# Two-layer graph network on 8 cores: the row maxima enter the transposed scores through free rows of the masked queries, and DVE adds the first norm's residual from a token-major copy of x

## The chip, the cores and the metric

One Trainium2 chip, all 8 of its cores. Each core computes 4 of the 32 graphs and talks to no other core. The time is device microseconds of the slowest core, the median of several executions. A profiled execution leaves a trace of each core; all rows below are of its slowest core, core 3, unless a row names another. The engines are PE (TensorE, the matmuls), PEld (its weight loads), DVE (VectorE), ACT (ScalarE), POOL (GpSimd) and SP, whose queue issues the transfers. Each runs its own list of instructions in order and waits for others through semaphores.

## The reference

For each graph, 256 nodes with 128 features, and a 256 x 256 matrix `adj` of 0 and 1. Two layers follow each other.

```python
# layer 0: attention with a value matrix for each edge code r, 8 heads of 16
q, k = heads(x @ Wq + bq), heads(x @ Wk + bk)
attn = softmax(q @ k.T / 4)                                   # over all 256 keys
out  = sum_r (attn * (adj == r)) @ heads(x @ Wv[r] + bv[r])
x1   = layer_norm(x + out @ Wo + bo)                          # the "first norm"
x2   = layer_norm(x1 + gelu(x1 @ W1 + b1) @ W2 + b2)
# layer 1: two graph attention hops, then a feed-forward block
for W, a in hops:
    Wh  = h @ W
    att = softmax(where(adj > 0, leaky_relu(Wh @ a1 + (Wh @ a2).T), -9e15), axis=1)
    h   = att @ Wh
x3   = layer_norm(x2 + h)
y    = layer_norm(x3 + relu(x3 @ w_ff1 + b1) @ w_ff2 + b2)
```

Everything is float32.

## The kernel before

The four graphs of a core (`b` = 0 to 3 in the code) go through the same steps, interleaved. Every engine's order of work is written out by hand, as a list of calls in `program` and a few calls ahead of it; nothing is scheduled by the tools. So the time depends on which call stands behind which on each engine.

**Scores, twice.** The softmax needs the maximum of each query's row. So PE first computes `scores(b, c)` (queries on partitions, `c` one of two halves of 128), DVE reduces each to row maxima (`reduce_max`, four for each graph, over 128 x 1024 elements each), and then PE computes the scores again, transposed (`scores_t`, keys on partitions), with the negative maximum already added, so that ACT can take the exponential straight from PSUM (`exp_unit`, four for each graph). A 32-row strip of the array holds two heads of 16 features. The queries are kept twice in `heads_qk`: copy 0 with the odd heads' rows zero, copy 1 with the even heads' rows zero. Keys stand in `heads_qk[:, 2]`, unmasked. In each strip of each query copy, 16 rows are therefore zero.

**The way of the maxima.** POOL splits the maxima into two bf16 parts (`split_max`), PE turns them into rows (`turn_max`, two bf16 transposes), ACT copies them to SBUF (`max_copy`), and in `scores_t` eight 16-bit matmuls with a selector `sel` (line 482) add them onto the eight float32 ones (line 478).

**The rest of layer 0.** DVE masks each exponential by the edge code (`mask`), PE multiplies by the values (`values`), DVE spreads the denominators (`spread_denominators`), ACT inverts them with a logarithm and an exponential (`inverse_denominators`), DVE multiplies (`normalize`). `attention_sum` then gathers the first norm's input in one PSUM tile: `go_around(b, 0)` puts x itself there by two transposes against the identity (line 536), one 16-bit matmul adds the bias (line 540), four matmuls add `mixed @ Wo` (line 556). DVE takes mean and variance (`statistics`), ACT the inverse deviation, DVE normalizes (`norm`), PE turns the result (`turn`) and ACT keeps it (`keep_turned`). Then follow `hidden` and `ff_sum`, and layer 1 (`front`, `front_wh`, `edges_in`, `edges`, `exps`, `weigh`, `back`).

**Three shared pairs of PSUM banks.** `SETS` lists the 16 sets of scores in the order in which they take these pairs. Each set has two units (half a set, one pair), and unit `at` may start once unit `at - 3` has been emptied, by a `reduce_max` or an `exp_unit`. So PE can run ahead of DVE and ACT by less than two sets.

**The start.** After seven matmuls on constants (`keep_busy`), `project_part` makes queries and keys of graph 0; ACT keeps the queries (`keep_q`), DVE the keys (`keep_k`). `keep_qk` on ACT does both for the others. `count_odd` and `take_signs` on ACT read all of `adj`; the first makes the `flag` on which PE and DVE branch into `program`.

## Time and profile before

| | |
|---|---|
| median of 3 executions | 120.94 us (120.49 to 121.13) |
| the profiled execution: its own time | 120.65 us |
| its span, slowest core (cores: 117.3 to 118.9) | 118.9 us |
| PE busy | 107.7 us, 91% |
| DVE busy | 89.7 us, 75% |
| ACT busy | 81.0 us, 68% |
| POOL busy | 11.7 us, 10% |

The time of an execution lies 1.75 us above the span of its slowest core. Busy shares are of the span. A busy PE is not a PE at its best rate: its matmuls overlap, and a matmul's duration covers what it waits inside the array; what a run of matmuls costs is read from the chain of work that ended last, where each piece stands with the time that it added.

### The profile page before, as it was taken

The numbers are of one execution on the slowest core, as the hardware profiler recorded it, in microseconds if no ns is written. First come the engines' busy times: TensorE is split into PE (matmuls) and PEld (weight loads), VectorE is DVE, ScalarE is ACT, GpSimd is POOL, SyncE is SP. The second block draws the span as 40 slices with busy tenths as digits, with TensorE's granted clock in tenths as the row PEclk, the third lists the DMA queues.
The fourth block names the chain that finished last, engine by engine and source line by source line (L and its number), as shares of the span: only waits on it lengthen the run. The fifth ranks groups of instructions, "written<-read, shape, count | busy, mean of one in ns | idle before, by whom it ended". The sixth has DMA issues, their size and how long they took to land.

```text
span 118.9 us, 2659 instructions; the slowest of 8 cores (117.3 to 118.9 us)
## 1 busy us (share of the span) xinstructions
PE 107.7 (91%) x1028; PEld 81.7 (69%) x1028; DVE 89.7 (75%) x246; ACT 81.0 (68%) x179; POOL 11.7 (10%) x32
## 2 busy tenths in 40 slices
PE   6999889989999999999999999999998999999900
PEld 6865465645675558657694877898867979989800
DVE  4129996999789977997994694577897868676760
ACT  4164834771395659967799959996899879278410
POOL 7179702000100001000000000000000000000000
PEclk9999999999999999999999999999999999999995
DMA  3899950000000000000000000000000000001111
GB/s 94 175 294 282 307 134 6 0 0 6 0 0 6 3 0 0 6 0 8 0 0 6 0 0 0 0 0 6 0 3 0 0 0 3 6 0 44 50 68 32
DMA packets 2422, 4.56 MB, mean 38 GB/s; under 512 B 227, under 2 KB 1766, under 8 KB 2278
## 3 DMA queue, kind: packets, MB, share of 16 engines
q1 hardware_dynamic: 2406, 4.34, 13.1%
q8 instruction: 10, 0.16, 0.6%
q14 instruction: 6, 0.05, 0.1%
HBM read 3.82 MB, written 0.52 MB: 37 GB/s over the span
## 4 chain that ended last, share of the span: by engine, by line
PE 60%; ACT 19%; DVE 13%; issue 3%; DVEq 0%
PE bank L496 9%; PE pair L478 6%; PE pair L454 6%; DVE row_max L693 5%; PE pair L588 5%; ACT hid L348 4%; PE pair L575 4%; PE bank L588 3%; PE bank L397 3%; PE bank L575 3%; ACT v_base L361 3%; ACT probs L308 3%; ACT hid L355 3%; PE pair L620 3%; DVE probs_one L711 3%
## 5 line engine op out<-in xcount | busy, mean ns | idle before, releaser
L711 DVE SCALAR_TENSOR_TENSOR probs_one<-adj_in,probs 128x1024 f32<-128x1024 int32 x16 | 19.3, 1218 | 2.8 <-ACT probs L308 2.8
L693 DVE TENSOR_REDUCE row_max<-pair 128x4 f32<-128x1024 f32 x16 | 19.1, 1218 | 2.4 <-PE pair L454 2.3
L308 ACT ACTIVATE probs<-pair 128x1024 f32<-128x1024 f32 x16 | 15.9, 1021 | 4.9 <-PE pair L482 4.9
L575 PE MATMUL pair<-heads_qk,w_late 128*128 128x256 f32 x48 | 12.1, 382 | 0.2 <-ACT heads_qk L327 0.2
L588 PE MATMUL pair<-w_late,hid 128*128 128x128 f32 x96 | 12.0, 275 | 0.0
L588 PEld LDWEIGHTS pair<-w_late,hid 128*128 128x128 f32 x96 | 11.4, 192 | 0.1
L348 ACT ACTIVATE hid<-pair,first 128x256 f32<-128x256 f32 x24 | 10.1, 488 | 1.8 <-PE pair L575 1.8
L454 PE MATMUL pair<-heads_qk 32*128 32x256 f32 x128 | 9.2, 399 | 1.6 <-DVE row_max L693 1.4
L478 PE MATMUL pair<-heads_qk 32*128 32x256 f32 x128 | 10.1, 400 | 0.4 <-ACT probs L308 0.2
L496 PE MATMUL bank<-probs,v_base 128*32 128x256 f32 x128 | 10.1, 387 | 0.0
L496 PE MATMUL bank<-probs_one,v_one 128*16 128x256 f32 x128 | 9.9, 379 | 0.0
L575 PEld LDWEIGHTS pair<-heads_qk,w_late 128*128 128x128 f32 x48 | 8.6, 190 | 1.2 <-ACT heads_qk L327 0.4
L454 PEld LDWEIGHTS pair<-heads_qk 32*128 32x128 f32 x128 | 6.0, 184 | 4.7 <-issue 2.4
L786 DVE BATCH_NORM_STATS2 stat<-pair 128x6 f32<-128x128 f32 x24 | 5.9, 287 | 3.7 <-PE pair L588 1.5
L361 ACT ACTIVATE v_base<-hid,neg_top 128x256 f32<-128x256 f32 x16 | 8.0, 504 | 0.5 <-DVE neg_top L840 0.5
L319 ACT ACTIVATE inv_std<-mean_var,eps 128x2 f32<-128x2 f32 x16 | 4.7, 292 | 5.1 <-DVE mean_var L790 4.8
L835 DVE SCALAR_TENSOR_TENSOR hid<-hid 128x256 f32<-128x256 f32 x16 | 6.1, 421 | 2.1 <-ACT hid L355 2.1
L478 PEld LDWEIGHTS pair<-heads_qk 32*128 32x128 f32 x128 | 5.3, 184 | 3.4 <-issue 2.0
L797 DVE TENSOR_SCALAR heads_qk<-pair,mean_var,inv_std 128x128 f32<-128x128 f32 x18 | 6.5, 402 | 0.7 <-ACT inv_std L322 0.7
L840 DVE CUSTOM_DVE_ANT_0 hid<-hid,hidden_bias 128x256 f32<-128x256 f32 x16 | 6.1, 420 | 0.0
L301 ACT COPY max_t<-pair 128x256 bf16<-128x256 bf16 x4 | 1.5, 372 | 6.5 <-PE pair L465 6.5
L496 PEld LDWEIGHTS bank<-probs_one,v_one 128*16 128x16 f32 x128 | 3.9, 97 | 2.8
(140 smaller groups left out, 212.6 us busy)
## 6 DMA issues: line engine op xcount, KB each, us to landing
adj_in<-in_adj_t SPq DMA_DIRECT2D x1, 1024.0 KB, 7.7
w_late<-in_w_late SPq DMA_DIRECT2D x1, 768.0 KB, 11.7
w_late<-in_w_late SPq DMA_DIRECT2D x1, 512.0 KB, 9.2
out_t<-result SPq DMA_DIRECT2D x4, 128.0 KB, 2.0
first<-in_first SPq DMA_DIRECT2D x1, 269.0 KB, 2.9
v_weights<-in_v_first SPq DMA_DIRECT2D x1, 256.0 KB, 4.7
x_rest<-in_x_t SPq DMA_DIRECT2D x1, 256.0 KB, 4.4
v_weights<-in_v_rest SPq DMA_DIRECT2D x1, 256.0 KB, 11.2
```

The source lines that it names most:

```text
L308: nc.scalar.activation(probs[:, b % 2, q, :], pair[at % 3][:].rearrange("p g i -> p (g i)"), ACT.Exp).then_inc(exp_done, 1)
L348: nc.scalar.activation(hid[b][:, c, :], (X_BANK, Y_BANK)[half][b][:, at:at + N], (ACT.Gelu, ACT.Relu)[f], bias=cols[:, col:col + 1]).then_ ...
L361: last = nc.scalar.activation(att[b][:, c, :], edge[b][:, c, :], ACT.Exp, scale=-1.0, bias=neg_top[b][:, c:c + 1], accum_out=total[b][:, c ...
L454: last = nc.tensor.matmul(banks[g][:, N * j:N * j + N], heads_qk[b][two, j, 128 * c:128 * c + 128], heads_qk[b][two, 2, :], start=True, st ...
L478: nc.tensor.matmul(banks[g][:, N * j:N * j + N], heads_qk[b][two, 2, 128 * c:128 * c + 128], heads_qk[b][two, j, :], start=True, stop=False)
L496: last = nc.tensor.matmul(PV_BANK[32 * g:32 * g + m, N * grp:N * grp + N], w, rhs, start=group_start, stop=True, skip_group_check=True)
L575: last = nc.tensor.matmul((X_BANK, Y_BANK)[half][b][:, at:at + N], (w1, wf1)[f][:, 128 * c:128 * c + 128], ff_in[b], start=True, stop=True)
L588: last = nc.tensor.matmul(X_BANK[b][:, 128 * t:128 * t + 128], hid[b][:, c, 128 * t:128 * t + 128], (w2, wf2)[f][:, c, :], start=False, st ...
L693: nc.vector.tensor_reduce(row_max[:, b % 2, c, 2 * half:2 * half + 2, :].rearrange("p g j -> p (g j)"), pair[at % 3][:].rearrange("p g (j ...
L711: nc.vector.scalar_tensor_tensor(out=heads(probs_one[:, q, :]), in0=code, scalar=1.0, in1=src, op0=ALU.is_equal, op1=ALU.mult).then_inc(ma ...
L797: last = nc.vector.tensor_scalar(unit[b][:, c, :], token_sum(b, n, c), mean_var[b][:, c, 0:1], inv_std[b][:, c:c + 1], ALU.subtract, ALU.mult)
L835: nc.vector.scalar_tensor_tensor(out=leaky[b][:, c, :], in0=edge[b][:, c, :], scalar=SLOPE, in1=edge[b][:, c, :], op0=ALU.mult, op1=ALU.ma ...
```

## The change

The maxima no longer go through 16-bit parts. `row_max` becomes a float32 tile of 128 columns for each half, with each maximum in a column that will land, once turned, on a free row: row 16 of the strip for the even heads, row 0 for the odd ones. `turn_max` turns it in float32 (`ident` in place of `identb`), and DVE adds the turned rows into the zero rows of the two query copies (`add_max`, two instructions for each graph, on a mask column `COL_TOP`). The keys are now kept twice as well, each copy with the other heads' rows zero and a 1 in the free row (`COL_MINE`, `k_bias`), so that the float32 matmul of queries and keys adds the maximum by itself. `split_max` on POOL, `max_copy` on ACT and the eight matmuls of line 482 in each `scores_t` are gone. `keep_k` and `keep_qk` get one more instruction for each graph.

The first norm's residual no longer goes through PE: x is loaded a second time, token-major (`x_tok`, 512 KB), ahead of the second part of `w_late`. `go_around(b, 0)` keeps only the bias, and `statistics(b, 0)` begins with one DVE addition of the PSUM tile onto `x_tok`; mean, variance and norm then read `x_tok` in SBUF.

The lists of calls of PE, ACT and DVE are written anew from start to end.

```diff
-                nc.scalar.activation(heads_qk[b][:, 2, :], PROJ_BANK[b][:, N:2 * N], ACT.Identity,
-                                     bias=cols[:, COL_QK + 1:COL_QK + 2]).then_inc(qk_ready, 1)
+                for odd in range(2):
+                    last = nc.scalar.activation(heads_qk[b][:, 2 + odd, :], PROJ_BANK[b][:, N:2 * N], ACT.Identity,
+                                                bias=k_bias[:, odd:odd + 1],
+                                                scale=cols[:, COL_MINE + odd:COL_MINE + odd + 1])
+                last.then_inc(qk_ready, 1)
...
-                keep_q(); keep_qk(1); keep_qk(2); keep_qk(3); count_odd(); max_copy(0); exp_unit(0, 0); exp_unit(0, 1)
-                exp_unit(0, 2); take_signs(); exp_unit(0, 3); max_copy(1); exp_unit(1, 0); inverse_denominators(0)
+                keep_q(); keep_qk(1); keep_qk(2); count_odd(); keep_qk(3); take_signs(); exp_unit(0, 0)
+                exp_unit(0, 1); exp_unit(0, 2); exp_unit(0, 3); inverse_denominators(0); keep_prepared()
...
+                def turn_max(b):
+                    pe.wait_ge(s_max, 4 * b + 4)
+                    if b == 0:
+                        pe.wait_ge(const_ready, 2)
+                    pe.wait_ge(*emptied(2 * SETS.index(("T", b, 0)) - 3))
+                    for c in range(NC):
+                        last = nc.tensor.transpose(max_bank(b)[:, 128 * c:128 * c + 128],
+                                                   row_max[:, b % 2, c].rearrange("p g k -> p (g k)"), ident[:])
+                    last.then_inc(maxt_mm, 1)
...
-                            nc.tensor.matmul(banks[g][:, N * j:N * j + N], heads_qk[b][two, 2, 128 * c:128 * c + 128],
-                                             heads_qk[b][two, j, :], start=True, stop=False)
-                        for g in range(4):
-                            two = slice(32 * g, 32 * g + 32)
-                            last = nc.tensor.matmul(banks[g][:, N * j:N * j + N], sel[two, j, :], max_t[b][two, :],
-                                                    start=False, stop=True)
+                                                    heads_qk[b][two, 2 + j, 128 * c:128 * c + 128],
+                                                    heads_qk[b][two, j, :], start=True, stop=True)
...
-                    at = (x_t[b], ff_in[b], hop_first[b], ff_in[b])[n]
-                    for c in range(NC):
+                    at = (None, ff_in[b], hop_first[b], ff_in[b])[n]
+                    for c in range(NC if n > 0 else 0):
...
-                project_part(0); project_part(1); project(1); scores(0, 0); project(2); scores(0, 1); project(3)
+                project_part(0); project_part(1); scores(0, 0); project(1); scores(0, 1); project(2); scores(1, 0)
...
-                    nc.vector.tensor_scalar(heads_qk[0][:, 2, :], FIRST_BANK[1][:, 0:N], cols[:, COL_QK + 1:COL_QK + 2],
-                                            None, ALU.add).then_inc(first_qk, 1)
+                    dve.wait_ge(q_bias_ready, 2)
+                    for odd in range(2):
+                        last = nc.vector.tensor_scalar(heads_qk[0][:, 2 + odd, :], FIRST_BANK[1][:, 0:N],
+                                                       cols[:, COL_MINE + odd:COL_MINE + odd + 1],
+                                                       k_bias[:, odd:odd + 1], ALU.mult, ALU.add)
+                    last.then_inc(first_qk, 1)
...
+                def add_max(b):
+
+                    dve.wait_ge(maxt_mm, b + 1)
+                    for j in range(2):
+                        last = nc.vector.scalar_tensor_tensor(out=heads_qk[b][:, j, :], in0=max_bank(b)[:, 0:N],
+                                                              scalar=cols[:, COL_TOP + j:COL_TOP + j + 1],
+                                                              in1=heads_qk[b][:, j, :], op0=ALU.mult, op1=ALU.add)
+                    last.then_inc(maxt_ready, 1)
...
+                    if n == 0:
+                        if b == 0:
+                            dve.wait_ge(tok_in, 16)
+                        nc.vector.tensor_tensor(x_tok[:, b], SUM_BANK[n][b][:, 0:N].rearrange(
+                            "p (c d) -> p c d", c=NC), x_tok[:, b], ALU.add).then_inc(added, 1)
+                        dve.wait_ge(added, b + 1)
```

**PE at the start.** The list of PE's instructions before, from the constants on (line 397 `keep_busy`, 403 `project_part`, 413 `project`, 454 `scores`):

```order
L397 MATMUL bank<-ones_w 128x128 x7
L403 MATMUL bank<-first 128x256
L403 MATMUL pair<-first 128x256
L413 MATMUL bank<-x_rest,first 128x256 x2
L454 MATMUL pair<-heads_qk 128x256 x8
```

The same place of the change (lines 383, 389, 440 and 399 are those four):

```order
L383 MATMUL bank<-ones_w 128x128 x7
L389 MATMUL bank<-first 128x256
L389 MATMUL pair<-first 128x256
L440 MATMUL pair<-heads_qk 128x256 x8
L399 MATMUL bank<-x_rest,first 128x256 x2
```

The first scores now stand ahead of graph 1's projection, straight behind their own inputs.

**DVE from the keys of graph 0 to the branch.** Before (676 `keep_k`, 693 `reduce_max`, 685 `keep_values`, 699 `check_codes`):

```order
L676 TENSOR_SCALAR heads_qk<-pair,first 128x256
L693 TENSOR_REDUCE row_max<-pair 128x4 x5
L685 TENSOR_TENSOR v_base<-bank,v_weights 128x16x16
L685 TENSOR_TENSOR v_one<-bank,v_weights 128x256
L693 TENSOR_REDUCE row_max<-pair 128x4
L699 TENSOR_SCALAR flag<-bank 128x1
L693 TENSOR_REDUCE row_max<-pair 128x4 x2
L884 TENSOR_LOAD flag
```

And in the change (659 `keep_k`, 680 `reduce_max`, 688 `add_max`, 670 `keep_values`, 695 `check_codes`):

```order
L659 TENSOR_SCALAR heads_qk<-pair,first,k_bias 128x256 x2
L680 TENSOR_REDUCE row_max<-pair 128x4 x7
L688 SCALAR_TENSOR_TENSOR heads_qk<-pair,first,heads_qk 128x256 x2
L670 TENSOR_TENSOR v_base<-bank,v_weights 128x16x16
L670 TENSOR_TENSOR v_one<-bank,v_weights 128x256
L695 TENSOR_SCALAR flag<-bank 128x1
L680 TENSOR_REDUCE row_max<-pair 128x4
L890 TENSOR_LOAD flag
```

Seven reductions run ahead of anything else, and the new `add_max(0)` stands in front of graph 0's values.

**DVE in the middle, around graph 0's denominators.** Before (770 `spread_denominators`, 711 `mask`, 776 `normalize`, 786 and 790 `statistics`), beginning with the second and third reduction of graph 2:

```order
L693 TENSOR_REDUCE row_max<-pair 128x4 x2
L770 STREAM_SHUFFLE denom<-bank 128x512
L693 TENSOR_REDUCE row_max<-pair 128x4
L711 SCALAR_TENSOR_TENSOR probs_one<-adj_in,probs 128x1024
L776 TENSOR_TENSOR mixed<-bank,denom_r 128x512
L711 SCALAR_TENSOR_TENSOR probs_one<-adj_in,probs 128x1024
L786 BN_STATS stat<-bank 128x6 x2
L790 BN_AGGR mean_var<-stat 128x2 x2
```

In the change (766, 688, 772, 680, 707, 784 the new addition onto `x_tok`, 788 and 792):

```order
L680 TENSOR_REDUCE row_max<-pair 128x4 x2
L766 STREAM_SHUFFLE denom<-bank 128x512
L688 SCALAR_TENSOR_TENSOR heads_qk<-pair,first,heads_qk 128x256 x2
L772 TENSOR_TENSOR mixed<-bank,denom_r 128x512
L680 TENSOR_REDUCE row_max<-pair 128x4
L707 SCALAR_TENSOR_TENSOR probs_one<-adj_in,probs 128x1024
L784 TENSOR_TENSOR x_tok<-bank,x_tok 128x256
L788 BN_STATS stat<-x_tok 128x6 x2
L792 BN_AGGR mean_var<-stat 128x2 x2
```

`add_max(1)` comes in behind the shuffle, `normalize(0)` moves ahead of a reduction and a mask, and one mask moves behind the statistics.

## Rows read from the trace of the kernel before

**Rows 1.** Cores: span and mean granted TensorE clock.

```profile
core 3: 118.9 us, clock 0.989
```

**Rows 2.** Busy time by stage: window, length, engines (x instructions), PE clock, DMA share, GB/s.

```profile
8.68:62.31 53.63, 51.11 (x632) 33.72 (x633) 48.62 (x70) 35.95 (x54) 6.99 (x17) 1.00 0.15 43
62.31:89.64 27.33, 26.12 (x199) 20.90 (x197) 19.52 (x85) 24.51 (x67) 0.00 (x0) 1.00 0.01 1
89.64:112.74 23.10, 22.81 (x160) 20.72 (x160) 17.29 (x77) 16.61 (x53) 0.00 (x0) 1.00 0.04 13
```

**Rows 3.** The chain that ended last, by engine.

```profile
PE 60%; ACT 19%; DVE 13%; issue 3%; DVEq 0%
```

**Rows 4.** The same chain in order of time, start: start, length, what.

```profile
6.12 1.42 PE bank L413 x4
7.54 1.12 PE pair L454 x16
8.68 1.24 DVE row_max L693
```

**Rows 5.** DVE's waits from 8.68 to 62.31 us: total, times, longest.

```profile
DVE probs_one L711 <- ACT probs L308: 2.8, 5, 0.9
...
DVE denom L770 <- PE bank L496: 1.1, 2, 0.7
DVE stat L786 <- PE pair L556: 0.7, 1, 0.7
```

**Rows 6.** Groups by form: shapes, count, busy us, mean ns of one, idle before.

```profile
L851 DVE TENSOR_SCALAR v_one<-pair,inv 128x128 f32<-128x128 f32 x12 | 3.7, 347 | 0.2
...
L564 PE MATMUL pair<-ident,heads_qk 128*128 128x128 f32 x18 | 3.4, 279 | 0.1
...
L315 ACT ACTIVATE denom_r<-denom_r 128x512 f32<-128x512 f32 x4 | 2.5, 630 | 0.1
...
L851 DVE TENSOR_SCALAR v_one<-wh_all,inv 128x128 f32<-128x128 f32 x4 | 1.0, 283 | 0.1
```

**Rows 7.** DVE's timeline: start, length, line, operation, tiles, count, idle before.

```profile
6.16 0.48 DVE L676 TENSOR_SCALAR heads_qk<-pair,first 128x256 f32<-128x256 f32 x1 [2.05 <-PE pair L403]
...
14.89 0.41 DVE L685 TENSOR_TENSOR v_base<-bank,v_weights 128x256 f32<-128x256 f32 x1
15.22 0.41 DVE L685 TENSOR_TENSOR v_one<-bank,v_weights 128x256 f32<-128x256 f32 x1
...
20.65 1.23 DVE L711 SCALAR_TENSOR_TENSOR probs_one<-adj_in,probs 128x1024 f32<-128x1024 int32 x1 [0.90 <-ACT probs L308]
```

**Rows 8.** Later pieces of the chain, PE: start, length, what.

```profile
18.82 0.11 PE pair L482 x4
...
43.47 0.11 PE pair L465 x2
...
55.18 0.22 PE pair L536 x2
...
82.98 0.22 PE pair L564 x2
```

**Rows 9.** PE's timeline of the first projection of graph 1, on core 3.

```profile
5.91 1.62 PE L413 MATMUL bank<-x_rest,first 128*128 128x256 f32 x4
```

**Rows 10.** The same on core 0.

```profile
5.02 1.03 PE L413 MATMUL bank<-x_rest,first 128*128 128x256 f32 x4
```

**Rows 11.** ACT's timeline before and around the first exponentials.

```profile
7.58 1.02 ACT L281 ACTIVATE heads_qk<-bank,q_bias,first 128x256 f32<-128x256 f32 x2 [1.17 <-PE bank L413]
8.49 0.47 ACT L284 ACTIVATE heads_qk<-bank,first 128x256 f32<-128x256 f32 x1
...
23.01 1.99 ACT L295 ACTIVATE hidden_bias<-adj_in,mhalf 128x2048 bf16<-128x2048 int32 x1
```

**Rows 12.** PE's timeline, the last `values` of graph 3: start, length.

```profile
65.02 0.61 PE L496 MATMUL bank<-probs_one,v_one 128*16 128x256 f32 x8
```

**Rows 13.** Transfers: KB each, us from issue to landing.

```profile
w_late<-in_w_late SPq DMA_DIRECT2D x1, 512.0 KB, 9.2
```

More of the change, by code:

```diff
@@ L657, in program @@
[L657 to L659 removed]
+                    make_values(2); scores_t(0, 1); make_values(3); scores(2, 0); more_values(more)
+                    values(0, 0, more); values(0, 1, more); values(0, 2, more); scores(2, 1); values(0, 3, more)
@@ L665, in _ @@
+                project(3); scores(1, 1); turn_max(0); make_values(0); sum_odd(); scores_t(0, 0); make_values(1)
                 pe.wait_ge(flag_ready, 1)
@@ L866, in program @@
[L866 to L870 removed]
+                    spread_denominators(0, more); add_max(1); normalize(0); reduce_max(2, 1, 1); mask(1, 0)
```

219 lines of the change are left out of this document (98 added, 121 removed).

## Prediction

> **What bounds the kernel now.** I read the cores first: core 3 has the longest span, 118.9 us [rows 1], and 1.75 us lie around it to the 120.65 us of that execution. My sum is made against this execution; the median of the runs shown, 120.94, lies 0.3 us higher, so the forecast below may come out that much low. The chain that ended last runs over PE for 60% of the span and over DVE for 13% [rows 3]. The windows then show three stages [rows 2]. From the first reduction (8.68 us) to the last mask (62.31 us), PE is busy 51.1 and DVE 48.6 of 53.6 us: two engines are nearly full and wait for each other in turn. From 62.31 to 89.64, ACT is busy 24.5 of 27.3 us and PE 26.1. From 89.64 to its last matmul at 112.74, PE is busy 22.8 of 23.1 us. So what is taken from PE counts in the last stage, and in the first only if DVE doesn't fill up. DVE's 5.0 idle us of the first stage are the reserve: 2.8 us wait for exponentials in five places, 1.1 for the sums of `values` before the shuffle, 0.7 for `attention_sum` [rows 5].
>
> **The start.** Before, the first scores stood behind graph 1's projection (6.12 to 7.54) and took 1.12 us, so the first reduction began at 8.68 [rows 4]. Now they wait only for queries and keys of graph 0. `keep_k` began at 6.16 and took 0.48 us [rows 7]; it becomes two instructions. Two such instructions of 256 columns start 0.33 us apart when each lasts 0.41 [rows 7]; with the longer duration here I take 0.40 between starts, and some 0.05 more for the second pointer operand, so the keys are ready at 7.1, the scores at 8.25 and the first reduction starts at 8.3: a gain of 0.38 us on core 3. `k_bias` adds one tiny instruction in DVE's 2.05 us wait ahead of `keep_k` [rows 7], which hides it; without that cover it would cost a few tenths. On core 0 the projection took 1.03 us, not 1.62 [rows 9, 10], so it gains less, but it isn't the slowest.
>
> **What PE loses and gains.** Four 16-bit matmuls of line 482 add 0.11 us to the chain [rows 8]; there are two such quartets in each of 8 `scores_t`: 16 x 0.11 = 1.8 us off. Two transposes of x add 0.22 us [rows 8], four times: 0.9 us off. `turn_max` turns in float32: two such transposes add 0.22 us where two 16-bit ones added 0.11 [rows 8], so 4 x 0.11 = 0.4 us on. Net 2.3 us off PE.
>
> A float32 transpose lasts 279 ns by itself [rows 6], and two add 0.22 us to the chain, because they overlap. The Trainium skill (TensorE: Matmul & The Clock Gate, Part 4: PE-mode transpose) gives some 275 ns for a transpose inside a kernel, mostly access latency. The trace agrees on the duration. Were that the price of each, an estimate from this page, `turn_max` would cost 4 x (0.55 - 0.11) = 1.8 us instead of 0.4 and the forecast would move to about 121; the row of the chain decides for 0.4.
>
> **What DVE gains.** `add_max` has no row. The nearest are an addition of a PSUM tile and an SBUF tile over 256 columns, 0.41 us, with the next one 0.33 us behind [rows 7], and `keep_k`, 0.48 us over 256 PSUM columns with a per-partition scalar [rows 7]. `add_max` has both an SBUF tensor and such a scalar, so I take the second: 0.40 + 0.40 us of DVE for a pair, 3.2 us for four. The bounds are 2.6 (two starts at 0.33) and 3.9 (two full 0.48, nothing overlapped). Nothing hides it: DVE's queue holds reductions and masks behind it, and PE's `scores_t` waits for it. The addition onto `x_tok` costs 0.42 us and its own wait 0.03, and gives back 0.06 us in each of two `bn_stats` and two `norm` instructions, by 347 against 283 ns for one operation on PSUM and on SBUF [rows 6]: 0.2 us net for each graph, 0 to 0.45 as bounds, of which graphs 0 and 1 fall into the first stage: 0.4. So DVE has 48.6 + 3.6 = 52.2 us there, 51.2 to 53.4 by the bounds.
>
> **What stays idle on DVE.** With the first reduction at 8.3, 52.2 us of work and no idle time, the last mask would end at 60.5 instead of 62.31: so DVE may idle 1.8 us before the stage gets longer. I let 1.6 stay. About 0.4 lies in the first eight reductions: every second one still waits for scores that wait for the reduction two before it. About 0.3 lies ahead of the first mask, which begins near 20.6 as before [rows 7]: ACT now has a fourth copy for each of graphs 1 to 3 (0.46 us each, since two starts lie in the 0.91 us from 7.58 to 8.49) and `take_signs` (1.99 us) ahead of the first exponential [rows 11]. About 0.7 lies ahead of `normalize(0)`, which now has only `add_max(1)` (0.8) between itself and the shuffle, while ACT's logarithm and exponential take some 1.3, 630 ns for the second [rows 6]. The other waits go, because work has come in where they were: exponentials 2 and 3 of graph 0 are no longer 2.0 us apart through `take_signs`, and `add_max` and a reduction stand before the masks that waited. The last mask then ends at 62.1, 0.2 us early.
>
> **The rest.** PE ended graph 3's last `values` at 65.63 [rows 12], 3.3 us behind the last mask, because its own list was full: two calls of `hidden` stood ahead. Now these come behind, and PE, with 1.8 us less in the first stage (1.8 - 0.4 + 0.44), is done with the same set about 0.5 us earlier than before. In the rest PE has 0.44 us less (the transposes of x for graphs 2 and 3, half of 0.9). In the second stage ACT takes `exps(0, 0)` ahead of its table switch, which should let the first hop run earlier; I count 0.2 us. Sum: 0.5 + 0.44 + 0.2 = 1.1 us off 120.65: **119.6 us**. Two moved things cost nothing by my reading. The copy of x (512 KB) goes ahead of the second part of `w_late`; a transfer of that size took 9.2 us to land [rows 13], and its first reader, graph 0's statistics, comes behind its masks, which begin at 20.65 [rows 7]. PE's branch moves ahead of `make_values(2)`, where PE waits for the first exponential to free a bank; the branch has no row, and without that cover it would lie within the chain's issue pieces, 3% of the span in all [rows 3]. POOL only loses work.
>
> **Rivals.**
> *DVE becomes the bound.* The maxima came to PE beside DVE's queue; now they pass through it, in order, behind shuffles and reductions. The place is `add_max(1)`: if the scores of graph 1 come late, ACT's exponentials come late and DVE waits again in front of every mask. It decides where more than 1.8 us of idle time is left in the first stage; with 3.5 us, as much as two thirds of today's, the last mask ends at 64.0, 1.7 us late, and with the 0.6 us that PE gains later the time is 121.8. For it speaks that DVE is at 97% of the stage in my sum; against it, that several of today's waits have work put in their place.
> *The array's lower clock.* On core 3 the four passes of graph 1's projection took 1.62 us, on core 0 1.03 [rows 9, 10]: core 3 still ran part of them at the lower of the two levels (1.2 against 2.4 GHz), though the granted clock reads 1.00. Now PE has nothing to do there from 6.12 to 7.1. If that keeps the lower level through the first scores, these take up to 1.1 us more, all of it ahead of the first reduction, and the slowest core sets the time: 119.6 + 1.1 = 120.7, no change. The Trainium skill (TensorE: Matmul & The Clock Gate, Part 1: The HAM clock gate) says that the array is throttled by default, that activity releases it, and that the moment isn't tied to the kernel's start. By that rule a gap in the first microseconds can put the release off. That the cores rise at different moments agrees; no row here has a gap at that place.
> *The work taken from PE counts in full.* If DVE's waits go entirely, PE is the bound everywhere and the time falls by 2.3 + 0.4: 117.9. For it speaks PE's 60% of the chain; against it, DVE's 52.2 us.
>
> **How the numbers follow.** Forecast, 119.6 (118.6 to 120.2): 0.42. PE in full, 117.9: 0.18. No change by the clock, or because ACT's second stage swallows the 0.5 us, 120.7: 0.21. DVE as bound, 121.8: 0.19. A measurement here tells about 0.5% from no change, 120.3 to 121.5 against the median. Faster: 0.42 + 0.18 and a little of the third, 0.62; within: 0.21; slower: 0.17. The range for 8 in 10 reaches into the rivals on both sides, 117.9 to 121.5.
>
> **What would show it.** Right: first reduction near 8.3 us on the late cores; DVE's work between there and the last mask 52.2 us, idle under 1.8; `add_max` pairs of 0.88 us; no 16-bit matmul left in `scores_t`; PE's last matmul near 111.6. Wrong: the first scores taking 2 us; DVE waiting for exponentials over 2 us; `add_max` instructions over 0.5 us; PE waiting for `add_max` in front of `scores_t` in every graph.

## The result and the profile after

The changed kernel is slower: the medians of 4 executions each are 122.72 us against 120.72, the ratio is 1.0157 with a 95% interval of 1.0109 to 1.0205. The forecast was 119.6, the range 117.9 to 121.5. The execution that left the profile below took 124.32 us, and as ratios in this text are formed without such slow ones, it is not in the ratio. One core stands out in it, and what this core shows turned out to be part of the answer.

Cores of the changed kernel, span and mean granted clock:

```profile
core 1: 122.4 us, clock 0.988
...
core 3: 120.3 us, clock 0.996
```

PE's timeline on core 3 of the changed kernel (start, length, line, count, idle time before): the end of graph 0's projection (L389), the first scores (L440), graph 1's projection (L399).

```profile
5.06 1.06 PE L389 MATMUL pair<-first 128*128 128x256 f32 x2
7.21 1.15 PE L440 MATMUL pair<-heads_qk 32*128 32x256 f32 x16 [1.09 <-DVE heads_qk L659]
8.29 1.13 PE L399 MATMUL bank<-x_rest,first 128*128 128x256 f32 x4
```

The same on core 1, the slowest:

```profile
5.14 1.06 PE L389 MATMUL pair<-first 128*128 128x256 f32 x2
7.29 2.09 PE L440 MATMUL pair<-heads_qk 32*128 32x256 f32 x16 [1.09 <-DVE heads_qk L659]
9.31 2.08 PE L399 MATMUL bank<-x_rest,first 128*128 128x256 f32 x4
11.31 2.09 PE L440 MATMUL pair<-heads_qk 32*128 32x256 f32 x16
```

PE has the gap that the prediction spoke of, 1.09 us on both. Behind it core 3 works at the higher level of the clock, core 1 at the lower one for three calls (2.09 against 1.15 us for the same scores, though the granted clock reads 1.00 for this stretch too); core 1 ends 2.7 us or more behind the others (DVE's last instruction at 118.97 us against 116.27 on core 0). The Trainium skill (TensorE: Matmul & The Clock Gate, Part 1: The HAM clock gate) says that the array is throttled by default and that activity releases it, at a moment not tied to the kernel's start; that one core of eight is late agrees.

That is one core. The other seven lost too, as core 3 shows. Busy time by stage on it (the columns of [rows 2]; the stages end at the last mask, at 89.64 us as in [rows 2], and at PE's last matmul):

```profile
8.42:62.27 53.85, 49.94 (x584) 32.34 (x588) 51.79 (x81) 36.82 (x56) 5.11 (x8) 1.00 0.17 55
62.27:89.64 27.37, 24.48 (x179) 20.11 (x171) 19.22 (x83) 24.66 (x63) 0.00 (x0) 1.00 0.00 1
89.64:114.20 24.56, 23.86 (x164) 21.12 (x164) 18.19 (x80) 17.98 (x56) 0.00 (x0) 1.00 0.03 8
```

The first stage ends at 62.27 us, as good as before (62.31). DVE's waits in it, beside [rows 5]:

```profile
DVE row_max L680 <- PE pair L440: 1.7, 3, 1.3
DVE mixed L772 <- ACT denom_r L302: 0.6, 1, 0.6
DVE v_base L670 <- PE bank L412: 0.4, 1, 0.4
DVE probs_one L707 <- ACT probs L295: 0.3, 1, 0.3
```

(1.3 of the first 1.7 us lie ahead of the first reduction.) From the last mask to PE's last matmul it took 50.43 us before and 51.93 now, although PE is busy for 48.34 us instead of 48.93: PE is idle for 3.6 us there, before 1.5, and 2.9 of the 3.6 us lie ahead of 89.64. How that part begins on core 3 of the changed kernel: the last `values` of graph 3 (L477), then the two calls of `hidden` (L556) that stood ahead of them before:

```profile
63.14 0.61 PE L477 MATMUL bank<-probs_one,v_one 128*16 128x256 f32 x8
63.69 1.99 PE L556 MATMUL pair<-heads_qk,w_late 128*128 128x256 f32 x8
```

Before, both were done at 65.63 us [rows 12]; now they are done at 65.68. Then PE waits 1.0 us. Its waits in the whole part (total, times, longest):

```profile
PE pair L545 <- DVE heads_qk L799: 1.0, 2, 0.7
PE bank L601 <- DVE v_one L853: 1.0, 1, 1.0
PE pair L517 <- DVE v_one L853: 0.5, 1, 0.5
PE bank L545 <- DVE heads_qk L799: 0.5, 1, 0.5
```

These are waits for DVE, for `norm` (L799) and `weigh` (L853). Before, the longest wait of PE in this part was one for ACT:

```profile
PE bank L575 <- ACT hid L348: 0.6, 1, 0.6
```

The chain that ended last (on the page of core 1; on core 3 it is much the same, with DVE at 37%) has turned with it; it ran over DVE for 13% before [rows 3]:

```profile
DVE 35%; PE 33%; ACT 21%; issue 8%; DVEq 0%
```

And DVE's new and changed groups (core 3: count, busy us, mean ns, idle before), beside [rows 6, 7]:

```profile
L799 DVE TENSOR_SCALAR heads_qk<-pair,mean_var,inv_std 128x128 f32<-128x128 f32 x12 | 4.3, 403 | 2.5 <-ACT inv_std L309 2.5
L688 DVE SCALAR_TENSOR_TENSOR heads_qk<-pair,first,heads_qk 128x256 f32<-128x256 f32 x8 | 3.5, 477 | 0.0
L799 DVE TENSOR_SCALAR heads_qk<-x_tok,mean_var,inv_std 128x128 f32<-128x128 f32 x8 | 2.4, 342 | 0.6 <-ACT inv_std L309 0.5
L788 DVE BATCH_NORM_STATS2 stat<-x_tok 128x6 f32<-128x128 f32 x8 | 1.9, 285 | 0.1
L788 DVE BATCH_NORM_STATS2 stat<-bank 128x6 f32<-128x128 f32 x6 | 1.5, 284 | 0.0
```

### The profile page after: what moved, and what is told of

Same layout as the page of the kernel before. It is cut to its first block, busy times and chain, and to the rows that moved or that the text cites. A ratio compares the mean times of both kernels' runs of the same rounds, so it can differ in the third digit from the quotient of the medians.

```text
span 122.4 us, 2519 instructions; the slowest of 8 cores (118.3 to 122.4 us)
## 1 busy us (share of the span) xinstructions
PE 107.5 (88%) x956; PEld 80.3 (66%) x956; DVE 93.9 (77%) x260; ACT 82.2 (67%) x178; POOL 9.5 (8%) x22
## 4 chain that ended last, share of the span: by engine, by line
DVE 35%; PE 33%; ACT 21%; issue 8%; DVEq 0%
DVE probs_one L707 10%; DVE row_max L680 6%; ACT hid L335 4%; PE pair L569 4%; PE pair L556 4%; PE pair L440 3%; PE pair L462 3%; PE bank L383 3%; PE bank L399 3%; DVE heads_qk L799 3%; DVE stat L788 2%; PE pair L607 2%; ACT L328 2%; ACT L325 2%; ACT hid L342 2%
## 5 line engine op out<-in xcount | busy, mean ns | idle before, releaser
L440 PE MATMUL pair<-heads_qk 32*128 32x256 f32 x128 | 11.1, 466 | 1.9 <-DVE heads_qk L659 1.1
L556 PE MATMUL pair<-heads_qk,w_late 128*128 128x256 f32 x48 | 11.8, 383 | 0.0
L440 PEld LDWEIGHTS pair<-heads_qk 32*128 32x128 f32 x128 | 7.0, 218 | 5.8 <-issue 2.3
L477 PE MATMUL bank<-probs,v_base 128*32 128x256 f32 x128 | 10.2, 386 | 0.3 <-issue 0.2
L462 PE MATMUL pair<-heads_qk 32*128 32x256 f32 x128 | 9.2, 400 | 1.0 <-DVE heads_qk L688 1.0
L477 PE MATMUL bank<-probs_one,v_one 128*16 128x256 f32 x128 | 10.0, 379 | 0.0
L788 DVE BATCH_NORM_STATS2 stat<-pair 128x6 f32<-128x128 f32 x18 | 4.4, 289 | 7.2 <-PE pair L569 5.5
L556 PEld LDWEIGHTS pair<-heads_qk,w_late 128*128 128x128 f32 x48 | 8.5, 190 | 1.2 <-issue 0.4
L462 PEld LDWEIGHTS pair<-heads_qk 32*128 32x128 f32 x128 | 5.8, 184 | 2.9 <-issue 1.2
L300 ACT ACTIVATE denom_r<-denom 128x512 f32<-128x512 f32 x4 | 2.5, 630 | 7.3 <-DVE denom L766 7.1
L269 ACT ACTIVATE heads_qk<-bank,q_bias,first 128x256 f32<-128x256 f32 x6 | 3.1, 565 | 6.2 <-PE bank L399 6.2
L799 DVE TENSOR_SCALAR heads_qk<-pair,mean_var,inv_std 128x128 f32<-128x128 f32 x12 | 4.3, 402 | 2.5 <-ACT inv_std L309 2.5
L477 PEld LDWEIGHTS bank<-probs,v_base 128*32 128x32 f32 x128 | 3.2, 108 | 4.6 <-issue 3.1
```

What stands on the lines that cost most here:

```text
L440: last = nc.tensor.matmul(banks[g][:, N * k:N * k + N], heads_qk[b][two, j, 128 * c:128 * c + 128], heads_qk[b][two, 2 + j, :], start=True ...
L462: last = nc.tensor.matmul(banks[g][:, N * j:N * j + N], heads_qk[b][two, 2 + j, 128 * c:128 * c + 128], heads_qk[b][two, j, :], start=True ...
L477: last = nc.tensor.matmul(PV_BANK[32 * g:32 * g + m, N * grp:N * grp + N], w, rhs, start=group_start, stop=True, skip_group_check=True)
L556: last = nc.tensor.matmul((X_BANK, Y_BANK)[half][b][:, at:at + N], (w1, wf1)[f][:, 128 * c:128 * c + 128], ff_in[b], start=True, stop=True)
L788: last = nc.vector.bn_stats(stat[b][:, c, :], token_sum(b, n, c))
L799: last = nc.vector.tensor_scalar(unit[b][:, c, :], token_sum(b, n, c), mean_var[b][:, c, 0:1], inv_std[b][:, c:c + 1], ALU.subtract, ALU.mult)
```

## Experiments

Three theories, in the expectations called theory 1, 2 and 3. **Clock:** PE's gap ahead of the first scores leaves a core at the lower level now and then, and the slowest core decides. **Order:** the second half of the three lists, which the change rewrote too, makes the rest longer. **DVE:** the added DVE work fills the first stage and pushes everything behind it, whatever the order.

Behind the start, the stages of a kernel repeat within 0.15 us from core to core (apart from cores with slow first scores, from e6, and from cores that begin early in the kernels with before's start, whose first stage is longer). So all runs fit into one table. Its columns: the start of the first reduction, on the latest core without slow first scores; the time from there to the end of the last mask (stage 1); from there to PE's last matmul (rest); how many of the 8 cores of the profiled execution were held at the lower level in the first scores or the projection behind them (low clock); and the ratio to before. "Old" lists are those of the kernel before, "new" ones those of the change. Times are in us.

| run | first red. | stage 1 | rest | low clock | ratio (95%) |
|---|---|---|---|---|---|
| before | 8.68 | 53.6 | 50.4 | 0 | 1 |
| changed | 8.43 | 53.8 | 51.9 | 1 | 1.0157 (1.0109 to 1.0205) |
| e1 gap filled | 8.54 | 53.8 | 51.9 | 0 | 1.0121 (1.0085 to 1.0157) |
| e2 second half old | 8.42 | 54.4 | 50.65 | 1 | 1.0115 (1.0066 to 1.0164) |
| e3 all lists old | 8.73 | 55.6 | 50.65 | 0 | 1.0185 (1.0149 to 1.0220) |
| e4 residual alone, old lists | 8.87 | 54.1 | 50.65 | 0 | 1.0047 (1.0020 to 1.0074) |
| e5 maxima alone, new lists | 8.44 | 53.6 | 51.9 | 1 | 1.0082 (1.0047 to 1.0116) |
| e6 block moved ahead | 8.42 | 53.85 | 56.3 | 1 | 1.0535 (1.0482 to 1.0588) |
| e7 short `add_max` | 8.51 | 53.55 | 51.9 | 1 | one run, 122.07 us |
| e8 longer gap | 9.59 | 53.5 | 51.9 | 7 | 1.0306 (1.0248 to 1.0363) |
| e9 order alone | 8.59 | 53.6 | 52.3 | 0 | 1.0119 (1.0096 to 1.0141) |
| e10 longer gap filled | 9.67 | 53.5 | 51.9 | 0 | 1.0159 (1.0134 to 1.0184) |
| e11 before, scores early | 8.01 | 54.3 | 50.4 | 0 | 1.0013 (0.9999 to 1.0026) |
| e12 maxima, best lists | 8.42 | 54.1 | 50.4 | 0 | 1.0024 (1.0010 to 1.0037) |
| e13 first piece old | 8.41 | 54.4 | 51.9 | 0 | one run, 122.23 us |
| e14 first piece new | 8.42 | 53.85 | 52.5 | 2 | one run, 123.99 us |
| e15 `weigh` moved | 8.42 | 53.85 | 51.9 | 0 | one run, 121.86 us |

**The gap: e1, e8, e10.** e1 fills it, e8 doubles it, e10 fills the doubled one.

```diff
 # e1, PE
-project_part(0); project_part(1); scores(0, 0); project(1)
+project_part(0); project_part(1); keep_busy(3); scores(0, 0); project(1)
 # e8, DVE, in keep_k ahead of the two keys
+for k in range(3):
+    nc.vector.tensor_scalar(spare[:, k], FIRST_BANK[1][:, 0:N], cols[:, COL_MINE:COL_MINE + 1], None, ALU.mult)
 # e10: e8 and, on PE, keep_busy(6) ahead of scores(0, 0)
```

What was expected of e1, e8 and e10, in this order:

> This kernel is the changed one with three short filler matmuls of PE between graph 0's projection and its first scores, where PE had nothing to do for 1.09 us; nothing else differs. Theory 1 (the gap puts the array's rise to the higher clock level off on a core now and then, and the slowest core decides): no core takes over 1.3 us for the first scores, no core ends more than 2 us behind the others, and the median falls from 122.7 to about 121.9; the rest of the loss (some 1 us) stays. If the gap has nothing to do with it, first scores of 2 us still occur on single cores in about the same share of executions, and the median stays at 122.7 +- 0.4.

> The changed kernel with three more instructions of 256 columns on DVE ahead of the keys of graph 0 (their result isn't used), so that PE waits about 1.2 us longer, some 2.3 us, between graph 0's projection and its first scores. Theory 1: the longer gap holds more cores at the lower level; at least two of the eight cores show first scores of about 2 us, and the median is over 124.5. If the gap has nothing to do with it, the cores shift by 1.2 us alike, first scores take 1.15 us on nearly all, and the median is 123.3 to 124.

> The kernel of e8 (three unused instructions of DVE ahead of the keys, PE's gap 2.3 us) with six filler calls of PE in the gap. Theory 1: the fillers keep PE working through most of the gap, first scores take 1.15 to 1.3 us on at least seven cores where e8 had one or two such, and the median falls from 124.3 to 123.0 to 123.5. If it is the later start of the scores and not the gap, or DVE's instructions, slow first scores stay on most cores.

PE on core 0 of e8 (start, length, line, count, idle before):

```profile
5.03 0.60 PE L390 MATMUL pair<-first 128*128 128x256 f32 x2
7.89 1.65 PE L441 MATMUL pair<-heads_qk 32*128 32x256 f32 x16 [2.27 <-DVE heads_qk L663]
9.47 2.08 PE L400 MATMUL bank<-x_rest,first 128*128 128x256 f32 x4
```

and on core 0 of e10, with the fillers (L384) in the gap:

```profile
5.00 0.60 PE L390 MATMUL pair<-first 128*128 128x256 f32 x2
5.43 1.50 PE L384 MATMUL bank<-ones_w 128*128 128x128 f32 x12
7.86 1.15 PE L441 MATMUL pair<-heads_qk 32*128 32x256 f32 x16 [0.93 <-DVE heads_qk L663]
8.94 1.13 PE L400 MATMUL bank<-x_rest,first 128*128 128x256 f32 x4
```

In e8 this core had already reached the higher level (0.60 us for the two matmuls that take 1.06 at the lower one) and fell back behind 2.27 idle us, during the scores: the granted clock is 0.68 from 7.80 to 9.50 us and 0.50 from 9.50 to 11.50. Seven of eight cores ran the scores or the projection behind them at the lower level. With work in the gap none did. Over all profiled executions: kernels with the gap of 1.09 us (changed, e2, e5 to e7, e13 to e15) had 7 slow cores of 64, all among the 22 whose last two matmuls of graph 0's projection still took 1.06 us; kernels with something in its place (before, e1, e3, e4, e9 to e12) had none of 64. The clock theory holds: the gap leaves cores at the lower level, and work in it keeps them from it. Its price on a core is 1.2 to 2.7 us at the end. On the median it is smaller than expected: e1 has 122.28 us where 121.9 was expected, 0.4 us below the changed kernel, and the intervals of the two ratios overlap, so this size isn't settled. (e8's median of 124.29 lies just under the 124.5 expected of it, e10's 122.95 just under its 123.0.)

**The order: e2, e9.** From graph 3's second scores on, e2 puts the old lists under the changed kernel, e9 the changed lists under the kernel before. DVE's list behind `spread_denominators(2)`, as e2 changes it (PE and ACT alike, e9 the other way round):

```diff
-mask(3, 1); keep_wh(0, 0); normalize(2); statistics(1, 0); mask(3, 2); norm(1, 0); mask(3, 3); edges(0, 0)
-statistics(2, 0); spread_denominators(3, more); norm(2, 0); weigh(0, 0); normalize(3)
+statistics(1, 0); normalize(2); keep_wh(0, 0); norm(1, 0); mask(3, 1); mask(3, 2); mask(3, 3); edges(0, 0)
+spread_denominators(3, more); statistics(2, 0); weigh(0, 0); normalize(3); statistics(1, 1); norm(2, 0)
...
```

What was expected of e2, then of e9:

> This kernel is the changed one up to graph 3's second scores; from there on PE, ACT and DVE go through the lists of the kernel before (norm and feed-forward of graph 1's first hop ahead of the last masks). The PE gap at the start stays. Theory 2 (the loss lies in the order of the second half): on a core with an undisturbed start DVE's last instruction ends about 1.5 us earlier than in the changed kernel, near 114.7 instead of 116.2, and the median is about 121.3. Theory 3 (DVE's added work in the first stage delays what follows whatever its order): DVE's last instruction ends within 0.4 us of 116.2 and the median stays near 122.5; the last mask would then end near 63 instead of 62.3, since graph 1's statistics and norm stand ahead of it again.

> The kernel before, with all its own operations, its start and its first half; only from graph 3's second scores on do PE, ACT and DVE follow the changed kernel's lists. If the loss lies in the order and not in the new operations, the part from the last mask to PE's last matmul is 51.5 to 52.0 us instead of 50.4, the first stage 0 to 0.6 us shorter than its 53.6, and the time 0.6 to 1.4 us above before. If the new operations cause it (added work on DVE, the addition onto x by tokens), that part stays at 50.4 to 50.7 and the time within 0.4 us of before.

Core 2 of e2, first stage and rest:

```profile
8.42:62.85 54.43, 49.88 (x567) 32.99 (x568) 52.10 (x80) 37.41 (x55) 5.18 (x9) 1.00 0.17 53
62.85:113.51 50.66, 49.05 (x356) 41.06 (x354) 37.27 (x162) 41.30 (x119) 0.00 (x0) 1.00 0.02 6
```

e2 gets the rest down to 50.65 us, 1.25 us less than the changed kernel, and pays 0.6 us of it back in the first stage, since graph 1's statistics and norm stand ahead of the last masks again. So the end moves by 0.7 us only: DVE's last instruction ends at 115.62 us on this core, between the two expectations (114.7 and 116.2), and the last mask at 62.85, near the 63 of theory 3. e9 has no operation of the change in it; core 3 of e9, first stage and rest:

```profile
8.21:61.79 53.58, 51.05 (x646) 32.96 (x650) 48.57 (x71) 34.84 (x54) 7.70 (x17) 1.00 0.15 45
61.79:114.12 52.33, 48.75 (x348) 41.62 (x348) 36.66 (x160) 42.71 (x118) 0.00 (x0) 1.00 0.01 5
```

Same work as before, 1.9 us longer in the rest (a little beyond the 52.0 expected) and nothing gained in the first stage: the order alone makes the kernel 1.2% slower. The order theory holds for the rest. But its price depends on the operations: 1.9 us with the old ones (e9), 0.7 us, both stages together, with the new ones (e2 against changed).

**Which calls: e6, e13, e14, e15.** ACT switches tables twice for `hidden_act(1, 0, ...)`; before, this stood ahead of the first `exps`, now behind. e6 moves that block back (and PE's `ff_sum(1, 0, ...)` with it):

```diff
...
-exps(0, 0); inverse_std(2, 0); inverse_denominators(3); gelu_table(); hidden_act(1, 0, 0); second_input(0); hidden_act(1, 0, 1); exp_table()
+gelu_table(); hidden_act(1, 0, 0); hidden_act(1, 0, 1); exp_table(); exps(0, 0); inverse_std(2, 0); inverse_denominators(3); second_input(0)
...
```

> The changed kernel with one block of the second half moved back ahead: the two table loads with hidden_act(1, 0, 0 and 1) ahead of exps(0, 0) and inverse_denominators(3) on ACT, and ff_sum(1, 0, 0 and 1) ahead of back(0, 0) on PE, as in the kernel before. If it is this block that makes the part behind the last mask 1.25 us longer than with the old lists (51.9 against 50.65 us), that part falls by 0.6 to 1.3 us and the time by as much, to about 121.3. If the loss comes from the order of the other calls (norms and statistics of graphs 1 to 3 on DVE), the part stays within 0.4 us of 51.9 or gets longer.

It was the wrong block: PE's `back(0, 0)` now waits 2.66 us for `weigh(0, 0)`, and behind this wait core 2 shows, by windows:

```profile
62.27:68.00 5.73, 5.66 (x55) 4.18 (x47) 3.09 (x14) 4.60 (x8) 0.00 (x0) 1.00 0.00 0
68.00:74.00 6.00, 3.34 (x15) 2.84 (x15) 1.76 (x6) 2.88 (x9) 0.00 (x0) 0.78 0.00 0
```

The granted clock, 0.78 there, fell on seven cores; on core 1, with the same wait and a granted clock of 1.00 in these 6 us, the rest took 54.9 us instead of 56.3 to 56.6. So 3.0 us of e6's loss against the changed kernel's 51.9 come without any loss of clock, the remaining 1.4 to 1.6 us go with it. The next three runs split the lists in two pieces (cut on PE behind `turn(3, 0)`, on DVE behind `norm(3, 0)`, on ACT behind `edges_in(0, 1)`): e13 has the old first piece, e14 the new one, each with the other kernel's second piece. e15 moves one call:

```diff
 # e15, DVE
-edges(0, 0); statistics(2, 0); spread_denominators(3, more); norm(2, 0); weigh(0, 0)
+edges(0, 0); statistics(2, 0); spread_denominators(3, more); weigh(0, 0); norm(2, 0)
```

What was expected of e13, e14 and e15:

> The changed kernel with the old order in the first piece of the second half only (on PE up to turn(3, 0) and turn(1, 1), on DVE up to norm(3, 0), on ACT up to edges_in(0, 1)); behind it the changed order. With the whole second half old the rest took 50.65 us, with the whole changed 51.9. If the first piece, where graph 1's feed-forward and its two table loads stand, carries the loss, the rest is 50.5 to 50.9 and the first stage 54.4; if the later piece does, the rest stays at 51.6 to 52.

> The other half: the changed kernel's order in the first piece, the old order behind it. If the first piece carries the loss, the rest is 51.6 to 52 us and the first stage 53.8; if the later piece does, the rest is 50.5 to 50.9, and with the first stage at 53.8 this order would be the best so far, 0.6 us ahead of the order of e2.

> The changed kernel with one call moved: DVE does weigh(0, 0) ahead of norm(2, 0), since PE's back(0, 0) waited 1.0 us for it at 66.7 us. If this wait is what PE never makes up, the rest gets 0.4 to 0.7 us shorter, to about 51.3. If it only comes first of a row of waits that a later part sets, it stays at 51.9 within 0.1.

With the first piece old or new the first stage is 54.4 or 53.85 us: that is where e2's 0.6 us come from. The rest is 50.65 only with both pieces old; old and new give 51.9, new and old 52.5, longer than either of e14's expectations. So the first piece alone doesn't carry the loss: behind an old first piece it lies in the later one, and a new first piece doesn't fit the old later one. In e15 PE's wait for `weigh` falls from 1.0 to 0.3 or 0.4 us and PE ends no earlier: what is taken from one wait is waited for later. Which call of the later piece holds it was not isolated.

**The new operations: e3, e4, e5, e7, e12.** e3 has all of them in the old lists, with each graph's `add_max` behind the third reduction of the next graph (graph 3's behind `mask(2, 1)`); e4 has only the residual, in the old lists; e5 only the maxima, in the new lists. e7 is the changed kernel with `add_max` over 32 of 256 columns; it leaves the other maxima out.

```diff
 # e4 against before: PE
-for c in range(NC):
+for c in range(NC if n > 0 else 0):
 # DVE, ahead of the first norm's statistics
+nc.vector.tensor_tensor(x_tok[:, b], SUM_BANK[n][b][:, 0:N].rearrange("p (c d) -> p c d", c=NC), x_tok[:, b], ALU.add)
 ...
 # e3, DVE
-reduce_max(2, 1, 0); spread_denominators(0, more)
+reduce_max(2, 1, 0); add_max(1); spread_denominators(0, more)
 # e5 against changed: the lines of e4 the other way round
 # e7 against changed, both operands and the output alike
-heads_qk[b][:, j, :]
+heads_qk[b][:, j, 0:32]
 ...
```

What was expected of e3, e4, e5 and e7:

> All new operations of the change (maxima by DVE, keys in two copies, residual by DVE) on the lists of the kernel before, with add_max put behind the last reduction of each graph and graph 1's projection ahead of the first scores again, so that PE has no gap at the start. Theories 1 and 2 together: no core starts late, first reduction near 8.8 to 9.2 on all cores (the fourth copy of keys), median between 120.0 and 121.2, not slower than before. Theory 3: DVE is the bound of the first stage, its idle time there falls under 1.5 us and the last mask ends at 63.5 or later; median 121.8 or more.

> The second part of the change alone: x by tokens added by DVE to the sum of attention, no transposes of x on PE, in the lists of the kernel before; the maxima stay as before. By the sum of the prediction PE loses 0.9 us and DVE gains 0.2 net for each graph: median 120.2 to 120.7, 0 to 0.5 us faster than before. If the added DVE work counts in full on a path over DVE (0.42 us in front of each of four statistics), it is 0.3 to 0.8 us slower.

> The first part of the change alone, in the changed kernel's own lists: maxima by DVE, but x comes back into the first norm's sum by float32 transposes on PE, and the copy of x by tokens is gone. If the residual costs what it cost in the lists of before (0.51 us between first reduction and last mask, 0.23 after it), the stretch from the first reduction to PE's last matmul is 0.7 us shorter than the changed kernel's 105.7, near 105.0, and the time is 0.5 to 0.8 us below the changed kernel, near 121.7. If PE's 0.9 us were worth what the prediction gave them, it is longer by 0.2 us or more, and the time is 122.5 or above.

> The changed kernel with add_max over 32 of the 256 columns, so that the maxima of the other columns are left out; everything else as it is. DVE loses some 0.28 us for each of eight instructions, 2.2 us in all, in the first stage. If DVE is what bounds that stage now (busy 52.1 of 53.8 us), it gets 1.6 to 2.2 us shorter, to about 51.8, with DVE's idle time still under 2.3 us. If PE (busy 50) or the loop over ACT's exponentials bounds it as much, it gets less than 1 us shorter and DVE's idle time rises by over 1 us.

Core 3 of e4, first stage and rest:

```profile
8.57:62.69 54.12, 50.85 (x627) 33.33 (x628) 49.13 (x72) 35.91 (x54) 7.80 (x17) 1.00 0.20 55
62.69:113.34 50.65, 49.04 (x356) 41.05 (x354) 37.27 (x163) 41.28 (x119) 0.00 (x0) 1.00 0.02 7
```

and its DVE waits in the first stage, beside [rows 5]:

```profile
DVE probs_one L713 <- ACT probs L310: 2.8, 5, 0.9
...
DVE denom L772 <- PE bank L498: 1.1, 2, 0.7
DVE x_tok L790 <- PE pair L558: 0.4, 1, 0.4
```

DVE has 0.51 us more work and 5.0 idle us, as before; the stage is 0.5 us longer. The waits for exponentials are the same 2.8 us to the digit. My reading is that they moved along with the work, since the exponentials hang, through PE, on what DVE did earlier. Here idle time was no reserve. In the rest PE gave up two transposes for each of two graphs and got 0.2 us longer. In the new lists the residual costs 0.2 us in the first stage and nothing in the rest (e5 against changed). The ratio of e5 lies further below the changed kernel's than these 0.2 us say; most executions behind the ratios left no trace, so how many of their cores were held at the lower level isn't known.

e3, first stage on core 3:

```profile
8.73:64.29 55.56, 49.86 (x563) 32.17 (x564) 52.32 (x80) 36.21 (x53) 6.14 (x9) 1.00 0.16 53
```

It adds the maxima to e4, and 1.4 us to the first stage. Theories 1 and 2 together expected it to be no slower than before; it is as slow as the changed kernel (median 123.04 us). So they are not the whole answer: in the old lists the new operations cost 2.2 us by themselves. Of theory 3's signs two are there, the late last mask (64.29 us) and the median, and one is not: DVE is idle for 3.2 us, not under 1.5.

By the DVE theory the changed kernel's stage, with DVE busy 51.79 of 53.85 us, should shrink with DVE's work. e7, core 0, the group of `add_max` and the stage:

```profile
L688 DVE SCALAR_TENSOR_TENSOR heads_qk<-pair,first,heads_qk 128x32 f32<-128x32 f32 x8 | 1.6, 241 | 0.0
```

```profile
8.42:61.98 53.56, 49.82 (x584) 32.26 (x588) 50.28 (x81) 36.69 (x56) 7.22 (x11) 1.00 0.18 57
```

1.5 us of DVE work less (51.79 to 50.28) make the stage 0.3 us shorter; the rest of it turns into waits for ACT's denominators and PE's values. The DVE theory, in the sense that DVE is the bound of the changed kernel's first stage, falls. What the added work costs depends on the lists that it stands in: 3.2 us of it made the stage 0.2 us longer in the changed lists, 3.7 us made it 1.9 us longer in e3's. The Trainium skill (Perfetto Trace Analysis, Optimization Strategies) advises, where the matmul engine is idle, to optimize those engines that block the critical path. Here a fifth of what was taken from DVE reached the stage's end.

e12 keeps the maxima, the changed start with e1's fillers, the changed first half and the old second half, and no residual by DVE:

> What the runs so far leave of the change: maxima by DVE with the changed kernel's start and first half, filler calls in PE's gap, the second half in the order before, and no addition of x by tokens. By the parts measured (first stage 53.9 to 54.4 us, the rest 50.4 to 50.7, first reduction 8.4, no slow first scores) it comes to 120.5 to 121.3, no more than 0.5% from before. If the second half of before needs the 0.6 us longer first stage in any case and the residual was hidden, it stays at 121.5 or above.

```profile
8.36:62.49 54.13, 50.13 (x572) 33.44 (x573) 51.49 (x78) 37.36 (x55) 5.66 (x9) 1.00 0.17 46
62.49:113.00 50.51, 49.00 (x359) 41.63 (x357) 36.84 (x161) 41.31 (x119) 0.00 (x0) 1.00 0.02 6
```

(core 3, first stage and rest). With 2.9 us more DVE work the first stage is 0.5 us longer than before, the rest is the same, and the time is 0.24% longer. So the maxima can be had at almost no loss, but nothing of PE's saving shows.

**The early start: e11.** Before, with only its first scores moved ahead of graph 1's projection and fillers in the wait:

```diff
-project_part(0); project_part(1); project(1); scores(0, 0); project(2); scores(0, 1)
+project_part(0); project_part(1); keep_busy(2); scores(0, 0); project(1); scores(0, 1); project(2)
```

> The kernel before with one step of the change's start: graph 0's first scores ahead of graph 1's projection on PE, with two filler calls in the wait for keys; everything else, the maxima by 16-bit matmuls too, as before. The first reduction should begin near 7.9 us on the late cores, 0.8 us earlier than before's 8.7. If the first stage keeps its 53.6 us, the time falls by 0.4 to 0.8 us, to about 120.1, faster than both kernels. If the stage is held by a later part (queries and keys of graph 1 come some 1.1 us later), it gets longer by as much and the time stays at 120.7 +- 0.3.

The first reduction is 0.7 us earlier on the latest cores and the first stage 0.65 us longer. Graph 1's projection now lies behind the first reduction, so that PE is busy for 52.16 us in the stage (core 3) instead of 51.11; that it is this work which makes the stage longer fits, but wasn't isolated. No version that was run beats the kernel before.

## Why the prediction was wrong

- **The start.** Keys ready at 7.1: they were, at 7.15 (6.16 and 0.99 us for both). First reduction 8.3: it was 8.42 on core 3. On the cores that rise early (0.59 to 0.60 us for the last two matmuls of graph 0's projection) a smaller gain was forecast, and there was a loss: their first reduction began at 7.2 to 7.5 us before and at 7.4 to 8.0 in the runs with the changed start and its gap of 1.09 us, where the scores wait for the second key instruction. And the sum left out a term: graph 1's projection, moved behind the first scores, falls into the first stage. e11 has this move alone, begins 0.7 us earlier and gains nothing.
- **The lower clock.** As a rival it had the right place and mechanism and the wrong size: 1.1 us, where a core pays up to 2.7, because the level stays low for up to three calls and not one. On the median it is about 0.4 us by e1.
- **The first stage.** DVE's work was forecast at 52.2 us and was 51.79; idle 1.6, it was 2.06; last mask 62.1, it was 62.27. The sum came out, and partly for its reasons: 0.4 us of wait between the first reductions and 0.6 ahead of `normalize(0)` were found where 0.4 and 0.7 were forecast. Partly it was luck: work 0.4 us too high and idle time 0.46 too low cancel (the three waits named add up to 1.4, not 1.6). And the 5 us of DVE's waits are a reserve in the new lists only; in the old ones they took up nothing of the residual's 0.5 us (e4) and some 1.75 of the maxima's 3.2 us (e3 against e4).
- **The cost of operations.** PE's busy time from the first reduction to its last matmul fell from 100.0 to 98.3 us, 1.8 where 2.3 were forecast, but graph 1's projection (1.05 us in e11) has come into that stretch; in e3, where it stands ahead, the fall is 1.1 us. In the first stage it fell by 1.2, not 1.8. Behind the first of the two float32 transposes of a `turn_max` the next matmul starts after 0.24 to 0.34 us, near the 0.22 forecast. The other estimate, 0.55, is excluded by that. The agreement on 275 ns that the prediction noted is one of unlike things: that figure of the Trainium skill (TensorE: Matmul & The Clock Gate, Part 4: PE-mode transpose) is for 16 bits. Here 279 ns is a float32 transpose; the 16-bit ones of line 465 before took 218. An `add_max` takes 477 ns, a pair 0.87 us as forecast. Of the addition onto x by tokens, `norm` gives back 0.06 us an instruction (405 to 342 ns), `bn_stats` nothing (284 and 285): 0.26 us for each graph by DVE's 0.51 us in e4, not 0.2.
- **"The rest".** This step failed, and it is the largest miss: 1.1 us were to be gained in it (0.5 + 0.44 + 0.2), and the part was 1.5 us longer. PE was to be "done with the same set about 0.5 us earlier"; the last `values` of graph 3 and the `hidden` calls, taken together, were done at 65.68 us where before they were done at 65.63, and then PE waited. "PE has 0.44 us less" is worth nothing there: PE's busy time fell by 0.59 us, but e4 is 0.2 longer, and e5 has the same 51.9 with the transposes. "Now these come behind" and "`exps(0, 0)` ahead of its table switch" were read as gains of the new order; e9 shows that this order costs 1.9 us by itself, e2 that the old one gives 1.25 back in this part, at 0.6 us in the first stage. The prediction priced the operations in detail and took the order behind the last mask as harmless.
- **The rivals.** DVE as the bound named the right sign, but its condition wasn't met (2.06 idle us in the first stage, not 3.5; last mask at 62.27, not 64.0), and e7 speaks against it. That PE's work counts in full is excluded by e4 and e12. That ACT's second stage swallows PE's gain was not tested by itself.

By place, the 1.9 us (0.0157 of 120.7) are then: 1.5 in the rest, 0.2 in the first stage, about 0.4 by cores held at the lower level, less some 0.25 at the start. By cause they can be split along the runs from before over e12 and e2 to the changed kernel, each from the first reduction to PE's last matmul (104.05, 104.55, 105.1 and 105.75 us): the maxima with the new first half cost 0.5, the residual 0.5, the new order of the second half 0.7; the clock and the start come on top as above. Taken in another order the shares differ, as e9's 1.9 us for the same order show. So the order of the second half is the largest single share, but not the whole loss. Why the later piece of the lists makes PE wait for DVE stays open below the level of the two pieces.

## What to carry to other kernels

Idle time of an engine that waits in a loop through other engines can move with the work that is added ahead of it, as in e4; count it as free only where what it waits for doesn't hang on that engine's own earlier work. Where a change comes with a rewritten order, price the order by itself, by running it under the old operations, and the operations under the old order, before either is argued about. A stage that ends at a marker such as the last mask gets shorter when work is moved behind the marker; judge it with the stage that follows. A new gap of PE in the first microseconds calls for filler matmuls or other work in it: here fillers cost nothing (e1's stages are the changed kernel's), and the slowest core pays for the one that misses the rise.

## What the hardware showed that was not expected

Five cores that had reached the higher level lost it behind a PE wait of some 2.3 us near the start (e8), and seven of eight cores lost it around a wait of 2.66 us in the middle of the kernel (e6: granted clock 0.72 to 0.82 between 68 and 74 us, 1.4 to 1.6 us on these cores). `bn_stats` reads 128x128 from SBUF no faster than from PSUM (285 and 284 ns), while a `tensor_scalar` does (342 and 403 to 405 ns). An `add_max` over 32 columns takes 241 ns, over 256 columns 477.
